# Attention B with a PSUM bank of its own for value projections, two sets of weight buffers, and another order of output tiles

**Profile.** How to read it: one execution, slowest core, us unless ns; L and a number is a source line. 1 busy time by engine, 2 the same in 40 slices (tenths; PEclk the granted TensorE clock), 3 DMA queues, 4 the chain that set the end, 5 groups by cost and what they waited for, 6 DMA issues and landing times. The chain is left out here.

```text
span 1719.2 us, 28814 instructions
## 1 busy us (share of the span) xinstructions
PE 1550.6 (90%) x9400; PEld 1334.2 (78%) x9400; DVE 1112.3 (65%) x2592; ACT 816.6 (48%) x2012; POOL 632.2 (37%) x550
## 2 busy tenths in 40 slices
PE   6699999999799999968888888989898878999998
PEld 4588888887688888857777777878787776888887
DVE  6577777777765555664766666666666678655555
ACT  3366666666433333236555555555555633233332
POOL 2676676776100000045555454445454520000000
PEclk9899999999899999989999999999999999999999
DMA  2100000000101000002121221212121210000001
GB/s 90 52 16 16 16 15 15 15 0 1 43 19 37 19 18 0 1 37 56 48 58 49 60 54 45 61 37 63 35 71 35 52 40 31 25 19 19 18 1 49
DMA packets 35232, 57.61 MB, mean 34 GB/s; under 512 B 9280, under 2 KB 29760, under 8 KB 35136
## 3 DMA queue, kind: packets, MB, share of 16 engines
q1 hardware_dynamic: 35136, 56.48, 11.4%
HBM read 29.18 MB, written 2.10 MB: 18 GB/s over the span
## 5 line engine op out<-in xcount | busy, mean ns | idle before, releaser
L378 POOL TENSOR_TENSOR ab_swapped<-ab_swapped,const 128x512 f32<-128x512 f32 x128 | 163.7, 1279 | 289.9 <-ACT ab_swapped L373 289.9
L1626 DVE TENSOR_TENSOR f_hidden<-ps,f_silu 128x512 f32<-128x512 f32 x128 | 87.7, 690 | 202.0 <-PE ps L116 201.9
L1516 ACT ACTIVATE f_silu<-ps 128x512 f32<-128x512 f32 x128 | 76.3, 598 | 283.0 <-PE ps L116 282.9
L114 PE MATMUL ps<-xh,f_wl 128*128 128x512 f32 x512 | 203.2, 397 | 1.5 <-DVE f_hidden L1626 1.5
L115 PE MATMUL ps<-xl,f_wh 128*128 128x512 f32 x512 | 202.8, 396 | 0.0
L116 PE MATMUL ps<-xh,f_wh 128*128 128x512 f32 x512 | 202.6, 396 | 0.0
L1115 ACT ACTIVATE ab_probs<-ab_probs,ab_negmax 128x128 f32<-128x128 f32 (+1 forms) x256 | 114.5, 448 | 151.7 <-DVE ab_negmax L1211 149.1
L1235 DVE SCALAR_TENSOR_TENSOR x<-ps,ab_inv,x 128x256 f32<-128x256 f32 x256 | 121.2, 474 | 88.3 <-PE ps L116 82.0
L1345 POOL TENSOR_TENSOR ab_qk<-ab_qk,ab_swapped 128x512 f32<-128x512 f32 x128 | 170.7, 1333 | 10.0
L73 POOL TENSOR_TENSOR rstd<-shifted,minus_half 128x4 f32<-128x4 f32 x16 | 17.1, 1066 | 358.7 <-DVE shifted L67 358.6
L626 ACT ACTIVATE aa_probs<-ps,aa_negmax 128x256 f32<-128x256 f32 x256 | 119.4, 473 | 59.7 <-DVE aa_negmax L709 52.0
(11 more groups left out here) (187 smaller groups left out, 4564.0 us busy)
## 6 DMA issues: line engine op xcount, KB each, us to landing
ab_probsT<-ab_squares SPq DMA_DIRECT2D x512, 48.0 KB, 1.9
f_stage<-wf_in SPq DMA_DIRECT2D x16, 768.0 KB, 4.2
b_stage<-wb_qkv_in SPq DMA_DIRECT2D x8, 768.0 KB, 4.4
a_stage<-wa_in SPq DMA_DIRECT2D x8, 608.0 KB, 3.8
x<-x_in SPq DMA_DIRECT2D x4, 512.0 KB, 7.2
bo_stage<-wb_out_in SPq DMA_DIRECT2D x8, 256.0 KB, 2.8
out<-x SPq DMA_DIRECT2D x4, 512.0 KB, 2.9
const<-const_in SPq DMA_DIRECT2D x1, 704.0 KB, 5.5
```

The source lines that it names most:

```text
L114: nc.tensor.matmul(out, ll, rh, start=start, stop=False)
L378: return engine.tensor_tensor(by_batch(out), by_batch(src), table(c, rows, col), ALU.mult)
L1626: nc.vector.tensor_tensor(hidden[:, m, :], UP(m), silu[:, m, :], ALU.mult).then_inc(hid_done, 1)
```

**Timings so far.**

| what | before |
|---|---|
| median of 3 runs | 1719.42 us (1718.95 to 1720.47) |
| the profiled execution: own time / span | 1721.0 / 1719.2 us |
| mean granted TensorE clock | 0.97 |
| TensorE matmul busy | 1550.6 us (90%) |
| VectorE busy | 1112.3 us (65%) |
| ScalarE busy | 816.6 us (48%) |
| GpSimd busy | 632.2 us (37%) |
| multiplication with the cosine table on VectorE, 128x512 | 690 ns |
| addition of half an output tile to x on VectorE, 128x256 | 474 ns |
| copy of half the rows crosswise on ScalarE, 64x512 | 583 ns |

**Computes.**

```python
x = x + attn_a(layernorm(x))
x = x + ffn(layernorm(x))        # 8 experts, gated
x = x + attn_b(layernorm(x))     # below
x = x + ffn(layernorm(x))

def attn_b(x, wq, wk, wv, wo):   # 16 heads of 128
    q, k, v = x @ wq, x @ wk, x @ wv
    q, k = rope(q), rope(k)
    s = (q @ k.T) / 128 + causal_mask
    return softmax(s) @ v @ wo
```

**Modification.** Value projections get bank 2, which attention B did not use. The weight buffers get a second set (`half`), and the splits for the next head pair are made in steps (0,3), (1,3) and (2,3) on ScalarE and (1,1), (2,1) and (3,1) on VectorE; the output weights are fetched at slot 1 instead of 3. In step 2 of a slot the two projections now come before output tile 0, and in step 3 output tile 1 comes before the value projection and tile 2 after it. The loop on TensorE and ScalarE runs over two head pairs at a time. The order of the rest on VectorE is as it was.

```diff
-        wh, wl = sb("wh", [P, 3, KD, 2 * P], F32R), sb("wl", [P, 3, KD, 2 * P], F32R)
-        woh, wol = sb("woh", [P, 2, D], F32R), sb("wol", [P, 2, D], F32R)
+        wh, wl = sb("wh", [P, 2, 3, KD, 2 * P], F32R), sb("wl", [P, 2, 3, KD, 2 * P], F32R)
+        woh, wol = sb("woh", [P, 2, 2, D], F32R), sb("wol", [P, 2, 2, D], F32R)
...
+        VALUES = c.ps[:, 2, :]
...
+        later = lambda it, half, s, by: (it + (s + by) // NG, half ^ ((s + by) // NG % 2), (s + by) % NG)
...
-                    if s == 3 and it + 1 < HP:
+                    if s == 1 and it + 1 < HP:
...
-            def project(it, s, i):
+            def project(it, half, s, i):
...
-                early = isinstance(n, int) and n < 2
-                if i == 0:
-
-                    if early:
-                        after(pe, rope_read, 3 * n)
-                        after(pe, swap_done, 3 * n)
-                    else:
-                        pe.wait_ge(values_done, 2 * n - 3)
-                elif i == 3 and not early:
-
-                    pe.wait_ge(values_done, 2 * n - 2)
-                else:
-
-                    before = (0, 4 * n, 4 * n + 1, 4 * n + 2)[i]
-                    after(pe, rope_read, before)
-                    after(pe, swap_done, before)
+
...
                 g = slice(s * G, (s + 1) * G)
                 for k in range(KD):
-                    ins = matmul3(nc, PROJ(i), (wh[:, i % 2, k, col], wl[:, i % 2, k, col]), (c.xh[:, k, g], c.xl[:, k, g]), k == 0, k == KD - 1)
...
+            def project_values(it, half, s, i):
...
-                before = (4 * n + 7, 4 * n + 10)[i]
-                before = min(before, ROPES) if isinstance(before, int) else before
-                pe.wait_ge(rope_read, before)
-                pe.wait_ge(swap_done, before)
-
-                after(pe, values_done, 2 * n - 1 + i)
+                after(pe, values_done, 2 * n + i)
...
                     for k in range(KD):
-                        ins = matmul3(nc, PROJ(i)[:, t * 2 * P:(t + 1) * 2 * P], (c.xh[:, k, tok], c.xl[:, k, tok]), (wh[:, 2, k, :], wl[:, 2, k, :]), k == 0, k == KD - 1)
+                        ins = matmul3(nc, VALUES[:, t * 2 * P:(t + 1) * 2 * P], (c.xh[:, k, tok], c.xl[:, k, tok]), (wh[:, half, 2, k, :], wl[:, half, 2, k, :]), k == 0, k == KD - 1)
...
+            def step(it, half, s, j):
                 first, last = is_first(it), is_last(it)
                 if exists(it, s, j, LEAD):
                     scores(*moved(it, s, j, LEAD))
                 if not (first and s == 0 and j == 0):
                     mix(*moved(it, s, j, -1))
                 if j == 0 and not (last and s >= NG - 2):
-                    project(*moved(it, s, 0, 2 * PAIRS)[:2], 2)
-                    project(*moved(it, s, 0, 2 * PAIRS)[:2], 3)
-                if j in (1, 3) and not (last and s == NG - 1):
-                    project_values(*moved(it, s, 0, PAIRS)[:2], j // 2)
+                    for i in (2, 3):
+                        project(*later(it, half, s, 2), i)
+                if j == 1 and not (last and s == NG - 1):
+                    project_values(*later(it, half, s, 1), 0)
+                if j == 0 and not (first and s <= 1):
+                    output(*later(it, half, s, -2), 3)
+                if j == 2 and not (last and s >= 1):
+                    for i in (0, 1):
+                        project(*later(it, half, s, 3), i)
                 if j >= 2 and not (first and s == 0):
-                    output(*moved(it, s, 0, -PAIRS)[:2], j - 2)
-                if j == 0 and not (first and s <= 1):
-                    output(*moved(it, s, 0, -2 * PAIRS)[:2], 3)
-                if j == 2 and not (last and s >= 1):
-                    project(*moved(it, s, 0, 3 * PAIRS)[:2], 0)
-                    project(*moved(it, s, 0, 3 * PAIRS)[:2], 1)
+                    output(*later(it, half, s, -1), j - 2)
+                if j == 3 and not (last and s == NG - 1):
+                    project_values(*later(it, half, s, 1), 1)
                 if j == 3 and not (first and s == 0):
-                    output(*moved(it, s, 0, -PAIRS)[:2], 2)
+                    output(*later(it, half, s, -1), 2)
                 if last and s == 3 and j == 0:
...
-            head_pair(0)
-            with pe.Fori(1, HP - 1) as it:
-                head_pair(it)
-            head_pair(HP - 1)
+            head_pair(0, 0)
+            with pe.Fori(0, HP // 2 - 1) as two:
+                head_pair(2 * two + 1, 1)
+                head_pair(2 * two + 2, 0)
...
-            def split_hi(it, part):
+            def split_hi(it, half, part):
...
                 if part == 0:
-                    after(act, proj_ready, 4 * NG * it)
+                    after(act, proj_ready, 4 * NG * (it - 1))
                 else:
-                    after(act, vproj_ready, 2 * NG * it)
-                nc.scalar.copy(flat(wh[:, parts[part]]), flat(stage[:, parts[part]])).then_inc(w_hi, 1)
-
...
-                after(act, out_ready, TG * NG * it)
-                nc.scalar.copy(woh[:], wo_stage[:]).then_inc(wo_hi, 1)
+                after(act, out_ready, TG * NG * (it - 1))
+                nc.scalar.copy(woh[:, half], wo_stage[:]).then_inc(wo_hi, 1)
...
-                nc.scalar.copy(values[:, s % 2, 2 * i:2 * i + 2, :], PROJ(i).rearrange("p (t d) -> p t d", t=2)).then_inc(values_done, 1)
+                nc.scalar.copy(values[:, s % 2, 2 * i:2 * i + 2, :], VALUES.rearrange("p (t d) -> p t d", t=2)).then_inc(values_done, 1)
...
+            def step(it, half, s, j):
                 first, last = is_first(it), is_last(it)
-                if s == 1 and j == 1 and not last:
-                    split_hi(it + 1, 0)
                 if exists(it, s, j, LEAD):
                     exps(*moved(it, s, j, LEAD))
-                if s == NG - 1 and j == 0 and not last:
-                    split_hi(it + 1, 1)
+                if s == 0 and j == 3 and not last:
+                    split_hi(it + 1, 1 - half, 0)
+                if s == 1 and j == 3 and not last:
+                    split_hi(it + 1, 1 - half, 1)
+                if s == 2 and j == 3 and not last:
+                    split_wo(it + 1, 1 - half)
...
-                if s == 1 and j == 0:
-                    split_wo(it)
...
-            def split_lo(it, part):
+            def split_lo(it, half, part):
                 dve.wait_ge(w_hi, 2 * it + part + 1)
-                nc.vector.tensor_tensor(flat(wl[:, parts[part]]), flat(stage[:, parts[part]]), flat(wh[:, parts[part]]).bitcast(F32), ALU.subtract).then_inc(w_lo, 1)
-
...
-                if s == 1 and j == 1 and not last:
-                    split_lo(it + 1, 0)
...
                 if j == 0:
-                    if s == NG - 1 and not last:
...
                         norm_rows(nc, c, norm, dve, s - 2)
-                if s == 1 and j == 1:
-                    split_wo(it)
+                if s >= 1 and j == 1 and not last:
+                    if s < NG - 1:
+                        split_lo(it + 1, 1 - it % 2, s - 1)
...
+            split_wo(0, 0)
```

More of the change, by code:

```diff
@@ L929, in project @@
                     pe.wait_ge(w_lo, 2 * it + 1)
-                early = isinstance(n, int) and n < 2
-                if i == 0:
-                    if early:
-                        after(pe, rope_read, 3 * n)
-                        after(pe, swap_done, 3 * n)
-                    else:
-                        pe.wait_ge(values_done, 2 * n - 3)
-                elif i == 3 and not early:
-                    pe.wait_ge(values_done, 2 * n - 2)
-                else:
-                    before = (0, 4 * n, 4 * n + 1, 4 * n + 2)[i]
-                    after(pe, rope_read, before)
-                    after(pe, swap_done, before)
+                after(pe, rope_read, 4 * n + i - 1)
+                after(pe, swap_done, 4 * n + i - 1)
                 col = slice((i // 2) * P, (i // 2) * P + P)
@@ L948, in project @@
                 for k in range(KD):
-                    ins = matmul3(nc, PROJ(i), (wh[:, i % 2, k, col], wl[:, i % 2, k, col]), (c.xh[:, k, g], c.xl[:, k, g]), k == 0, k == KD - 1)
+                    ins = matmul3(nc, PROJ(i), (wh[:, half, i % 2, k, col], wl[:, half, i % 2, k, col]), (c.xh[:, k, g], c.xl[:, k, g]), k == 0, k == KD - 1)
                 ins.then_inc(proj_ready, 1)
-            def project_values(it, s, i):
+            def project_values(it, half, s, i):
                 n = slot_no(it, s)
@@ L999, in mix, with output @@
                 nc.tensor.matmul(out[:, P:T], v(1), columns(slice(2, 3)), start=False, stop=True).then_inc(pv_done, 1)
-            def output(it, s, t, bank=OUT, before=1):
+            def output(it, half, s, t, bank=OUT, before=1):
                 n = slot_no(it, s)
@@ L1016, in output @@
                 for h in range(2):
-                    ins = matmul3(nc, bank[:, h * D:(h + 1) * D], (mh[:, s % 2, h, tok], ml[:, s % 2, h, tok]), (woh[:, h, :], wol[:, h, :]), True, True)
```

(97 more changed lines are left out.)

**Forecast.** The prediction took TensorE to set the pace in attention B, nearly without gaps. It summed 34 us for the output weights' wait and 11 us for the slots to 45 us, 1719 to 1674 us; predicted 1675 us, range 1658 to 1698 us.

**Outcome.** The edit saved 3.5% of the run time.

| kernel | median | ratio to before, 95% interval |
|---|---|---|
| before, same chips | 1719.95 us (1718.95 to 1720.69) | |
| changed | 1659.24 us (1658.99 to 1661.12) | 0.965 [0.9633, 0.9666] |

A forecast was written before the change was run, and what follows sets the result against it.

The forecast's parts named there:

- The output weights' wait: Once per head pair in attention B, TensorE's 6.6 us wait and low clock become 1.7 us: 34 us gained over seven.
- a wait of 1.7 us for the first weight part's split: At the next step's projections: VectorE's split ends near 1059.9, while TensorE could project near 1058.2.
- leaves the clock alone: No fall of TensorE's clock after the shorter wait; otherwise 21 us come back and the time is 1695 us.
- The slots' own waits: In each of 28 slots, bank and output bank waits of 1.8 us become 1.4 us: 11 us gained.
- The chain named: On VectorE, two 0.69 us rotations, a maximum and a transpose between additions of tiles 0 and 1; third tile waits 1.4 us.
- The rival with the unchanged order of VectorE: Later output tiles hold up VectorE; TensorE loses 2 us more in 28 slots, about 1730 us; chance of slower 0.04.

**Why the prediction was right in direction and too small.**

The forecast was 1675 us, 45 less than before, within 1658 to 1698 us; measured are 1659.2 us, 60.7 less and near the lower end. The main cause of the 60.7 us is that TensorE's recurring waits in attention B shrank at two places. A plain slot, one without a wait for weights, went from 18.8 to 17.6 us (34 us over 28), and the excess of the slot in which TensorE waited for the output weights' lower part went from 6.3 us in the mean to 1.3 (35 us over seven). A third thing, not foreseen, gives 11 us back. Of the parts of the change, the value projections' own bank is worth 34 to 35 us, alone (1684.7 us) or on top of the second buffer set (1694.7 to 1660.7 us). The new order of TensorE's work is worth another 34 us where there is one buffer set (1684.7 to 1651.0 us) and nothing clear of the spread where there are two (1660.7 to 1659.2 us).

**The output weights' wait, forecast at 34 us, came out at 35.** The forecast said that the 3.6 us wait and the half clock behind it go, that a wait of 1.7 us for the first weight part's split takes their place, and that it leaves the clock alone. The new wait is listed at 1.1 us (1.3 by the slot's length), and the clock stays at 1.00. That the sums agree so well is in part luck: the old wait with its low clock was put at 6.6 us and cost 6.3, the new one was put at 1.7 and cost 1.3, and the two misses nearly cancel. The forecast also did not say which part of the change takes the wait away. With the own bank and the new order alone, one buffer set and the old places of the splits, the kernel took 1651.0 us and had no such wait: the 1.1 us wait for the first weight part and the two projections of 2.8 us behind it fill the time of the split. With the own bank alone, and the old order, it took 1684.7 us and all seven waits of 3.6 us stood. With the buffers alone it took 1694.7 us and the seven were gone. Either cure is enough; together they do the work once.

**The slots' own waits, forecast at 11 us, came out at 34: this is the step that failed.** The forecast put 1.8 us of waits a slot before and 1.4 us after, the latter for the third output tile, which has to wait until VectorE has done two rotation products, a maximum, a transpose and the second tile's addition. By the slots' lengths the waits cost about 2.2 us before (18.8 us, against 16.6 with none of them left) and 1.0 us after (17.6 against 16.6), so the step is worth 1.2 us a slot and not 0.4. The chain named was the right one: with the rotation products put ahead of the first output tile's addition, 28 waits went and the time fell to 1629.1 us. Its length was wrong: the wait is listed at 0.78 us and not 1.4. The forecast gives no working for the 1.4 us; a sum of durations would make the chain too long, as instructions on VectorE that follow each other overlap. VectorE's timeline in the changed kernel between the additions of tiles 0 and 1:

```profile
1019.95 1.28 DVE L378 TENSOR_TENSOR ab_qk<-ps,const 128x512 f32<-128x512 f32 x2
...
1021.14 0.28 DVE L1200 CUSTOM_DVE_ANT_0 ab_probs<-ps,const 128x128 f32<-128x128 f32 x1
...
1021.69 0.16 DVE L1205 RECIPROCAL ab_inv<-ab_total 128x2 f32<-128x2 f32 x1
1021.77 0.56 DVE L1210 STREAM_TRANSPOSE ab_squares<-ab_probs 128x384 f32<-128x384 f32 x1
...
1022.25 0.96 DVE L1224 SCALAR_TENSOR_TENSOR x<-ps,ab_inv,x 128x256 f32<-128x256 f32 x2
```

Two products of 0.69 us each advance the engine by 1.19 us, and the maximum and transpose by 1.11, so the next addition begins 2.30 us after the first product. The second error is that a listed wait is less than what it costs: 0.72 us listed cost 0.96 (with the own bank alone, slots went from 18.8 to 17.9 us), and 0.78 listed cost 1.03 (slots from 17.6 to 16.6 us when it went).

**The loop over two head pairs was left out of the sum, and costs 11 us.** The loop's body covers two head pairs now. At each of TensorE's two jumps back to its start it waits 2.9 us and then runs 5 to 6 us at the granted clock of 0.50; the slots there are 5.5 and 5.9 us longer. With the loop written out the kernel took 1647.6 us, 11.6 less, at a clock of 1.00 there. The kernel before had no visible wait at its five jumps over half as long a body. The Trainium skill, Runtime: NRT & Kernel Launch, Instruction fetch mechanics, says that prefetch is sequential, and that a taken branch to a page outside the window held must wait for a DMA fetch of it. The traces agree as far as they go: waits of 2.7 to 4.7 us at the jumps of the long body, none with the jumps gone, and in the changed kernel a packet of the instruction queue near the start and another near the end of each wait (between 1001.0 and 1001.5 us and between 1004.0 and 1004.5 us at the first). Whose instructions a packet holds is not shown. How long a body may be before this sets in was not tried, nor whether the 768 KB of weights loaded at the same time lengthen the wait.

**The rival with the unchanged order of VectorE,** by which output tiles placed later would cost 2 us more in each slot, did not occur; that order did cost 1.0 us a slot, as moving the rotation products showed.

So 34 + 11 = 45 us forecast, 35 + 34 - 11 = 58 by the parts, 60.7 measured. The own bank with the new order alone, which gives 69 us with no second buffer set and no longer loop, beats the change as a whole by 8 us.

**What to carry to other kernels.**

When one wait can be covered by moving other ready work into it, try that before a second set of buffers, and look at what the second set asks of the loop: here a body twice as long cost 11.6 us, and the buffers added 3.4 us to the own bank and the new order (1651.0 to 1647.6 us with the loop written out). Cost a recurring wait by the distance between like instructions from one round to the next, not by the listed idle time, and a chain on one engine by start-to-start distances, not by a sum of durations. And when TensorE's order is changed, look at the order of the engine that frees its banks: moving two products per slot there was worth another 30 us.

**What the runs showed of the hardware.**

- **The low clock after a wait has no fixed price.** After a wait of the same 3.6 us, TensorE ran 6 us at 0.50 in the stretch read from the kernel before (1062 to 1068 us), and about 3 us in the one read with the own bank only (1044.7 to 1047.6 us); by the slots' lengths, wait and low clock together cost 6.5 us in most head pairs of before but 5.4 in one, and 5.2 or 5.4 with the own bank. Waits of 1.1 us left the clock at 1.00; those of 2.9 us at the jumps took it to 0.50.
- **A split on VectorE and an operation on GpSimd hold each other up.** All engines' timeline, kernel before, VectorE and GpSimd lines:

```profile
1056.94 1.27 POOL L378 TENSOR_TENSOR ab_swapped<-ab_swapped,const 128x512 f32<-128x512 f32 x1
...
1057.29 2.01 DVE L1195 TENSOR_TENSOR ab_wl<-b_stage,ab_wh 128x1024 fp32r<-128x1024 f32 x1 [1.51 <-ACT ab_wh L1095]
...
1058.29 2.13 POOL L1345 TENSOR_TENSOR ab_qk<-ab_qk,ab_swapped 128x512 f32<-128x512 f32 x1
```

The same in the changed kernel:

```profile
1031.54 1.28 POOL L378 TENSOR_TENSOR ab_swapped<-ab_swapped,const 128x512 f32<-128x512 f32 x1
...
1032.32 1.58 DVE L1184 TENSOR_TENSOR ab_wl<-b_stage,ab_wh 128x1024 fp32r<-128x1024 f32 x1
...
1032.89 2.15 POOL L1334 TENSOR_TENSOR ab_qk<-ab_qk,ab_swapped 128x512 f32<-128x512 f32 x1
```

In both, the split ends 1.1 us after GpSimd's product does (1058.2 to 1059.3, 1032.8 to 1033.9), however early it began, and GpSimd's next addition takes 2.1 us instead of 1.3. In the first head pair the same split began ahead of an operation of GpSimd's (749.09 against 749.26 us, kernel before) and took 1.22 us. So the split's start, 0.4 us later relative to the product, is what made it 1.58 us and not 2.01, but it does not set when the split ends, and it does not explain the shorter wait: with the own bank and the new order alone the split took 2.02 us, and TensorE's wait for it was again 1.1 us. The Trainium skill, SBUF — State Buffer, SBUF: two separate sides, says that VectorE and GpSimd share a port pair, that an operation of VectorE with two SBUF inputs needs it, and that whoever starts first holds it for the whole instruction. The trace agrees: the split that began first took 1.22 us and that operation of GpSimd's 1.91 instead of 1.01; the splits that began second ended 1.1 us after the product.
